# Edge products straight from PSUM, one-hots moved to ScalarE, the tile index innermost

**Trace summary.** The page is one execution under the profiler, slowest core; times in us unless marked ns, Lnnn a source line. Parts: engine busy times, 40 slices in busy tenths (PEclk is TensorE's granted clock), DMA queues, the critical chain, the costliest instruction groups (busy, mean ns, idle before and its releaser), DMA issues.

```text
span 3642.7 us, 77785 instructions
## 1 busy us (share of the span) xinstructions
PE 2856.3 (78%) x21301; PEld 1950.8 (54%) x21301; DVE 3344.0 (92%) x5965; ACT 2555.5 (70%) x3957; POOL 2780.6 (76%) x2359
## 2 busy tenths in 40 slices
PE   5777777777688878888778888878877888878787
PEld 3445555454455555555555555555555555555554
DVE  6998899999799999999989999999998999999998
ACT  4666565666477777777767777777776777777776
POOL 5778878777377777777767777777776777777775
PEclk8999998999798898889989888998888988998998
DMA  7443333333222222222112222222212222222221
GB/s 135 118 115 113 113 116 114 116 115 116 61 52 49 51 51 49 50 53 49 49 46 49 49 51 51 49 49 52 51 41 55 49 49 50 53 49 49 52 51 30
DMA packets 234480, 242.82 MB, mean 67 GB/s; under 512 B 70072, under 2 KB 156794, under 8 KB 234324
## 3 DMA queue, kind: packets, MB, share of 16 engines
q1 hardware_dynamic: 158404, 186.59, 17.5%
q0 software_dynamic: 75488, 54.16, 8.3%
q10 hardware_dynamic: 560, 1.81, 0.2%
HBM read 200.22 MB, written 42.10 MB: 67 GB/s over the span
## 4 chain that ended last, share of the span: by engine, by line
POOL 64%; issue 21%; DVE 9%; DMA 3%; PE 2%; DVEq 1%; SPq 0%; ACT 0%; ACTq 0%
POOL xg L306 55%; POOL yg L306 8%; DMA yg<-y_table,idx_dst 2%; DVE spread L496 2%; DVE prod L449 1%; PE acc L902 1%; DVE msg L468 1%; DMA hi_all<-hi_rows 1%; DVE cols_new L384 1%; DVE onehot L486 1%; DVE prod L438 0%; DVE x_masked L394 0%; DVE rest L475 0%; DVE prod L610 0%; DVE src_pairs L536 0%
## 5 line engine op out<-in xcount | busy, mean ns | idle before, releaser
L306 POOL DMA_INDIRECT xg<-node_table,idx_src x1764 | 2059.3, 1167 | 629.3 <-issue 536.7
L902 PE MATMUL acc<-onehot,spread 128*128 128x392 bf16 x9408 | 1777.6, 350 | 214.2 <-DVE spread L496 214.2
L902 PEld LDWEIGHTS acc<-onehot,spread 128*128 128x128 bf16 x9408 | 955.7, 104 | 923.9 <-DVE spread L496 231.0
L701 ACT ACTIVATE dist<-iota,neg_hi 128x392 bf16<-128x392 f16 x1960 | 1042.6, 609 | 10.4 <-issue 10.4
L306 POOL DMA_INDIRECT yg<-y_table,idx_dst x588 | 719.3, 1223 | 204.9 <-issue 166.4
L468 DVE TENSOR_REDUCE msg<-prod 128x128 f32<-128x2048 f32 (+1 forms) x392 | 787.3, 2008 | 0.0
L847 PE MATMUL w_ps<-w_now,ea 112*128 112x256 bf16 x2352 | 382.4, 292 | 491.0 <-ACT prod L729 490.9
L708 ACT ACTIVATE onehot<-dist 128x1960 bf16<-128x1960 bf16 x392 | 719.4, 1835 | 37.8 <-PE acc L902 4.7
L438 DVE TENSOR_TENSOR prod<-prod,xg 128x1024 f32<-128x1024 f32 x588 | 693.4, 1219 | 2.4 <-DMA xg<-node_table,idx_src 2.4
L729 ACT ACTIVATE prod<-w_ps 128x1024 f32<-128x1024 f32 x588 | 590.9, 1005 | 7.0 <-PE w_ps L847 6.9
L496 DVE TENSOR_TENSOR spread<-dst_pairs,parts 128x1024 bf16<-128x1024 bf16 x882 | 577.5, 683 | 0.0
(11 more groups left out here) (126 smaller groups left out, 1518.2 us busy)
## 6 DMA issues: line engine op xcount, KB each, us to landing
cols_now<-one_hot_columns SPq DMA_DIRECT2D x294, 196.0 KB
ea<-edge_parts SPq DMA_DIRECT2D x294, 192.0 KB, 2.4
xg<-node_table,idx_src POOLq DMA_INDIRECT x1764
one_hot_columns<-cols_new SPq DMA_DIRECT2D x50, 392.0 KB
hi_all<-hi_rows SPq DMA_DIRECT2D x50, 196.0 KB
yg<-y_table,idx_dst POOLq DMA_INDIRECT x588
edge_parts<-yh SPq DMA_DIRECT2D x147, 64.0 KB
lo_all<-lo_rows SPq DMA_DIRECT2D x100, 64.0 KB
```

The lines of the kernel that those rows point to most:

```text
L306: pool.indirect_dma_start(out=to[:, b, t * width:(t + 1) * width], out_offset=None, in_=rows, in_offset=bass.IndirectOffsetOnAxis(ap=idx[w ...
L701: ins = nc.scalar.activation(dist[:, t - first, :], iota[:], ACT.Abs, bias=neg_hi[:, bass.ds(local * G + t, 1)])
L902: last = nc.tensor.matmul(acc[:, 0:HI], spread[:, b, n, t * P:(t + 1) * P], onehot[:, b, t, :], start=False, stop=end and k == 2 and t == ...
```

**Starting point.**

| what | value |
|---|---|
| time, median of 3 (lowest, highest) | 3645.97 us (3644.41, 3648.46) |
| profiled execution, its span | 3644.84 us, 3642.7 us |
| granted TensorE clock, share of full | 0.895 |
| busy over the span: PE, VectorE, ScalarE, GpSimd | 78%, 92%, 70%, 76% |
| busy in 1900 to 2400 us (a layer): PE, VectorE, ScalarE, GpSimd | 407.28, 474.22, 382.50, 396.99 us |
| two groups of a layer, from the pick at 2200.24 us to that at 2217.97 us | 17.73 us |
| VectorE idle ahead of the pick, every second group (issue) | 0.55 us |
| gathers in a layer: shortest, median, longest | 940, 945, 1972 ns, and 0.30 us between two |
| gathers of the first pass, mean of 588 | 1223 ns |
| busy in 100 to 900 us (first pass): PE, VectorE, ScalarE, GpSimd | 609.48, 723.04, 482.86, 640.15 us |

**Reference program.**

```python
def _nnconv(x, src, dst, edge_attr, Wn, bn, Wr, b, n_nodes):
    w = jax.nn.relu(edge_attr @ Wn + bn).reshape(E, f_in, f_out)
    msg = jnp.einsum('ei,eio->eo', x[src], w)
    sums = jax.ops.segment_sum(msg, dst, num_segments=n_nodes)
    cnt = jax.ops.segment_sum(jnp.ones((E,), dtype=x.dtype), dst, num_segments=n_nodes)
    aggr = sums / jnp.maximum(cnt, 1.0)[:, None]
    return aggr + x @ Wr + b
```

**Change tried.**

- The products of a layer read PSUM directly: `scalar_tensor_tensor` computes max(w, 0) times the gathered row, in four pieces of 512 elements. `evacuate` is gone; the matmuls of `weights` wait for the products instead of the copies.
- In the layers ScalarE makes all eight one-hots of a group; in the first pass VectorE makes two instead of three.
- The tile index is the innermost one in products, messages, parts, masks and spreads. One mask instead of three is made per group and kind, and the scatter's weights are read with a step of 8 elements (16 bytes).
- Nodes are counted in the first layer, by eight matmuls more per group with the mask as weights; `crow` and `ccol` are gone from the first pass.
- In the first pass ScalarE copies the edge features to PSUM, and the products read them there. The low part is made later, in a function of its own. The two buffers of the fetch share one PSUM bank. The loop over the layers is written out on VectorE and TensorE.

```diff
-FIRST_ACT_TILE = (3, 3)
+FIRST_ACT_TILE = 2
...
             def products(g, u, b, h):
...
-                dve.wait_ge(S["evac_done"], upto(g - GROUPS, 2, h + 1))
-                view = prod[:, b, h * HALF * FF:(h + 1) * HALF * FF].rearrange("p (t o i) -> p t o i", o=F, i=F)
-                nc.vector.tensor_tensor(
-                    view, view, xg[:, b, h * HALF * F:(h + 1) * HALF * F].rearrange("p (t i) -> p t i", i=F)
-                    .unsqueeze(2).broadcast_to([P, HALF, F, F]), ALU.mult).then_inc(S["prod_done"], 1)
+                dve.wait_ge(S["w_done"], upto(g - GROUPS, 2, h + 1))
+                for k in range(2):
+                    t = h * HALF + k * 2
+                    ins = nc.vector.scalar_tensor_tensor(
+                        out=prod[:, b, :].rearrange("p (o x) -> p o x", o=F)[:, :, t * F:(t + 2) * F],
+                        in0=w_ps[h][:, k * 512:(k + 1) * 512].rearrange("p (o x) -> p o x", o=F), scalar=0.0,
+                        in1=xg[:, b, t * F:(t + 2) * F].unsqueeze(1).broadcast_to([P, F, 2 * F]),
+                        op0=ALU.max, op1=ALU.mult)
+                ins.then_inc(S["prod_done"], 1)
...
-                shape = [P, G, LO, F // 2, 2]
+                shape = [P, LO, F, G]
                 nc.vector.tensor_tensor(
-                    spread[:, b, n, :].rearrange("p (t a o two) -> p t a o two", a=LO, o=F // 2, two=2),
-                    pairs.rearrange("p (t a two) -> p t a two", a=LO, two=2).unsqueeze(3).broadcast_to(shape),
-                    parts[:, b, n, :].rearrange("p (t o two) -> p t o two", o=F // 2, two=2).unsqueeze(2).broadcast_to(shape),
+                    spread[:, b, n, :].rearrange("p (a o t) -> p a o t", a=LO, o=F),
+                    mask.rearrange("p (a t) -> p a t", a=LO).unsqueeze(2).broadcast_to(shape),
+                    parts[:, b, n, :].rearrange("p (o t) -> p o t", o=F).unsqueeze(1).broadcast_to(shape),
                     ALU.mult).then_inc(S["s_ready"], 1)
...
@@ VectorE @@
             def layer_group(g, u, local, b, behind=True):
                 pick(g, local, b)
                 if behind:
-                    spread_part(g - 1, 1 - b, 0, dst_pairs_of(local - 1))
+                    low_part(g - 1, 1 - b)
+                    spread_part(g - 1, 1 - b, 0, mask_of(1, local - 1))
                 sum_picks(g, b)
                 if behind:
-                    spread_part(g - 1, 1 - b, 2, dst_pairs_of(local - 1))
-                    spread_part(g - 1, 1 - b, 1, dst_pairs_of(local - 1))
+                    spread_part(g - 1, 1 - b, 1, mask_of(1, local - 1))
+                    spread_part(g - 1, 1 - b, 2, mask_of(1, local - 1))
                 products(g, u, b, 0)
                 products(g, u, b, 1)
-                one_hots(g, local, b, range(FIRST_ACT_TILE[1]))
                 reduce_group(g, b, S["hi_part"], F)
                 split_message(g, b, msg, S["red_done"], upto(g, 1, 1))
...
@@ ScalarE @@
             def layer_group(g, local, b, behind=True):
-                evacuate(g, b, 0)
                 if behind:
                     copy_high(g - 1, 1 - b, msg, S["red_done"], upto(g, 1, 0))
                     copy_mid(g - 1, 1 - b)
-                evacuate(g, b, 1)
-                one_hots(g, local, b, FIRST_ACT_TILE[1])
+                one_hots(g, local, b, 0)
...
@@ TensorE @@
             def weights(g, u, b):
...
-                    pe.wait_ge(S["evac_done"], upto(g - GROUPS, 2, h + 1) - 2)
+                    pe.wait_ge(S["prod_done"], upto(g, 2, h + 1) - 2)
...
             def fetch(g, u, b):
...
-                pe.wait_ge(S["pick_prod"], upto(g - GROUPS, 1, 0) - 1)
+                pe.wait_ge(S["pick_prod"], upto(g - GROUPS, 1, 0))
...
+            def scatter(g, local, b, k, end=False):
...
+                if k == 1:
+                    mask = masks[:, bass.ds(local * (2 * LO * G) + LO * G, LO * G)].rearrange("p (a t) -> p a t", a=LO)
                     for t in range(G):
-                        last = nc.tensor.matmul(acc[:, 0:HI], spread[:, b, n, t * P:(t + 1) * P], onehot[:, b, t, :],
-                                                start=False, stop=end and k == 2 and t == G - 1)
+                        nc.tensor.matmul(q0[0:LO, 0:HI], mask[:, :, t], onehot[:, b, t, :],
+                                         start=False, stop=end and t == G - 1)
+                for n in range(3):
+                    pe.wait_ge(S["s_ready"], upto(g, 3, n + 1))
+                    columns_of = spread[:, b, n, :].rearrange("p (x t) -> p x t", t=G)
+                    for t in range(G):
+                        last = nc.tensor.matmul(acc[:, 0:HI], columns_of[:, :, t], onehot[:, b, t, :],
+                                                start=False, stop=end and n == 2 and t == G - 1)
```

More of the change, by code:

```diff
@@ L100, in gnn_kernel @@
         neg_hi = sb("neg_hi", [P, TILES])
[L101 to L105, removed]
+        masks = sb("masks", [P, GROUPS * 2 * LO * G], bf16)
         ys = sb("ys", [P, CH1])
@@ L145, in gnn_kernel @@
         whi, wmid, wlow = (w_split[:, n * LAYERS * FF:(n + 1) * LAYERS * FF] for n in range(3))
[L146 to L148 removed]
+        dist = sb("dist", [P, G, HI], bf16)
         x0_t = sb("x0_t", [P, HI])
@@ L167, in gnn_kernel @@
         v_n, d_n, sq_n = u_n, us_n, agg_n
+        counts = sb("counts", [LO, HI])
+        lane_rows = sb("lane_rows", [LO, P])
         sum_n = sb("sum_n", [QUARTER, 32])
         std_n = sb("std_n", [QUARTER, 32])
-        rc_s = sb("rc_s", [QUARTER, 32])
-        rc_n = sb("rc_n", [QUARTER, 4 * P])
         tab_n = sb("tab_n", [QUARTER, 4 * P])
@@ L178, in gnn_kernel @@
         q1 = pb("q1", [P, 512])
-        fetched_ps = (cnt, q1)
+        ea0_ps = (q0, cnt)
         names = """loads_late bdt_in iota_in idx_src_in idx_dst_in zeroed prep prod_done red_done
-            silu_done s_ready oh_dve oh_act dist_done w_done evac_done scat_done cnt_oh cnt_mm y_mm x_in
+            silu_done s_ready oh_dve oh_act dist_done w_done  scat_done   y_mm x_in
             y_copied y_written ys_in y_high y_sub1 y_mid y_sub2 y_out table_written
@@ L326, in _ @@
         def _(dve):
-            for n, k in (("prod_done", 4), ("red_done", 2), ("s_ready", 6), ("oh_dve", 2), ("cnt_oh", 2), ("pick_prod", 2),
+            for n, k in (("prod_done", 4), ("red_done", 2), ("s_ready", 6), ("oh_dve", 2), ("pick_prod", 2),
                          ("picked", 2), ("x_mask_done", 2), ("rest_done", 2)):
@@ L429, in _ @@
             mask_x(0, 0, 0)
+            first_view = [prod[:, b, 0:G * ROW_Y].rearrange("p (o t j) -> p o t j", o=F, t=G) for b in range(2)]
             def products(g, u, b, h):
@@ L435, in products, with multiply @@
                     dve.wait_ge(S["picked"], upto(g - GROUPS, 1, 1))
-                dve.wait_ge(S["evac_done"], upto(g - GROUPS, 2, h + 1))
-                view = prod[:, b, h * HALF * FF:(h + 1) * HALF * FF].rearrange("p (t o i) -> p t o i", o=F, i=F)
-                nc.vector.tensor_tensor(
-                    view, view, xg[:, b, h * HALF * F:(h + 1) * HALF * F].rearrange("p (t i) -> p t i", i=F)
-                    .unsqueeze(2).broadcast_to([P, HALF, F, F]), ALU.mult).then_inc(S["prod_done"], 1)
+                dve.wait_ge(S["w_done"], upto(g - GROUPS, 2, h + 1))
[7 more added lines that the diff above has]
+                ins.then_inc(S["prod_done"], 1)
             def first_products(g, u, b):
-                dve.wait_ge(ea0_in[b], u * 16 + 16)
-                dve.wait_ge(S["red_done"], upto(g, 1, 1) - 1)
-                def multiply(rows, first, last):
+                dve.wait_ge(S["ea0_copied"], g + 1)
+                def multiply(rows, at, first, last):
                     w = last - first
                     return nc.vector.tensor_tensor(
-                        prod[:, b, first * ROW_Y:last * ROW_Y].rearrange("p (t o j) -> p t o j", o=F, j=F_EDGE0),
+                        first_view[b][:, :, first:last, :].rearrange("p o t j -> p t o j"),
                         rows.rearrange("p (t o j) -> p t o j", o=F, j=F_EDGE0),
-                        ea0_now[:, b, first * F_EDGE0:last * F_EDGE0].rearrange("p (t j) -> p t j", j=F_EDGE0)
+                        at[:, first * F_EDGE0:last * F_EDGE0].rearrange("p (t j) -> p t j", j=F_EDGE0)
                         .unsqueeze(2).broadcast_to([P, w, F, F_EDGE0]), ALU.mult)
@@ L488, in one_hots, with spread_part @@
                 ins.then_inc(S["oh_dve"], 1)
-            def spread_part(g, b, n, pairs):
+            def spread_part(g, b, n, mask):
                 ready, count = ((S["hi_part"], g + 3), (S["mid_part"], g + 3), (S["low_done"], g + 1))[n]
@@ L494, in spread_part, with mask_of, spread_group @@
                 dve.wait_ge(S["scat_done"], upto(g, 1, 0) - 1)
-                shape = [P, G, LO, F // 2, 2]
+                shape = [P, LO, F, G]
                 nc.vector.tensor_tensor(
-                    spread[:, b, n, :].rearrange("p (t a o two) -> p t a o two", a=LO, o=F // 2, two=2),
```

(136 more changed lines are left out.)

41 lines of the change are left out of this document (11 added, 30 removed).

**Outcome.** New time over old: 1.0099, so slower.

The changed kernel took 3682.83 us, the median of four runs (3679.71 to 3684.66), beside 3646.57 us for the kernel before: a ratio of 1.0099, with a 95% interval of 1.0081 to 1.0116. It is slower by 1%, though VectorE's busy share fell from 92% to 84%.

The account below looks back on a forecast made before the run. VectorE was taken to bound the layers, about 8.86 us per group of eight tiles, and held-up gathers the first pass. 3646 - 150 - 60 + 10 gave about 3445 us, range 3350 to 3570 us.

Parts of the forecast that it names:

- 150 us saved in the layers: Three layers: VectorE's group falls from about 8.86 to 8.35 us, net about -0.5 us, 150 us over 294 groups.
- 60 us saved in the first pass: First pass: count one-hots, two of three masks and the products' SBUF operand go, saving 0.6 us per group, 60 us.
- 10 us added by the counts: First layer: counts add about 1.4 us per group on TensorE, which may cost some 10 to 20 us; summed as 10.
- What the forecast said of gathers: First pass: it is paced by gathers (2.41 us) held up by chains of two-operand VectorE work.
- ScalarE with all eight one-hots and two short copies: Layers: ScalarE drops the evacuation, makes eight one-hots, 8 x 0.53 + 2.9 + 0.6, about 7.8 us, just under VectorE.
- VectorE sets the pace: Three layers: VectorE, busy 474 of 500 us, is the first limit; GpSimd is close behind.
- The four fused products: Layers, VectorE: four fused 512-element operations out of PSUM, 0.66 us each, take 2.65 us against 2.3 us for two now.
- 8.35 us was forecast: Layers: time per group of eight tiles after the change, against about 8.86 us before.
- The way to a slower kernel: Scatter on TensorE: weight loads of 0.3 us make it 7.2 us, TensorE about 9.9 us per group, kernel near 3950 us.
- Fused products at 0.8 us each: Layers, VectorE: alternative case in which slower fused products leave the layers about level.

**Why the prediction was wrong.**

The forecast was 3445 us: 150 us saved in the layers, 60 us saved in the first pass, 10 us added by the counts. The kernel took 3682.83 us.

**The step that failed is the first pass.** It was forecast to shrink by 60 us because it is paced by gathers that VectorE's two-operand work holds up, and that work gets less. It grew by 164.4 us (from 943.5 to 1107.9 us), and this is the main cause of the measured outcome. The forecast counted the work that engines gain and lose, and did not ask when the input of the one added operation arrives. The copy of the edge features to PSUM runs on ScalarE one group ahead of its use; the load it reads is issued by the sync engine only behind the six stores that close a group, 4.9 us after the first of them (512.79 to 517.73 us), and lands 3 us later. Before, VectorE read the same data in SBUF only 6.6 us after the load's issue, and waited for nothing:

```profile
510.88 0.34 SPq L264 DMA_DIRECT2D ea_now<-in_ea  x1
...
517.45 1.01 DVE L449 TENSOR_TENSOR prod<-yg,ea_now 128x512 f32<-128x512 f32 x2
```

Now ScalarE waits 388.9 us in 49 copies, with the middle part, the spreads and the next stores in line behind it: two groups take 21.7 us instead of 18.2 us, and 49 x 3.5 us is about the whole difference. The runs show it from both sides. With the copies kept and only their load issued ahead of the stores the kernel took 3441.68 us and the pass ended at 868.3 us; with the copies taken out it took 3466.24 us; with the copies alone put into the kernel before, that one took 3931.47 us.

**What the forecast said of gathers held.** With the copies kept and the load moved ahead, the mean of the first pass's 588 gathers fell from 1223 ns before to 1097 ns. That is 74 us in all, and the pass is 75.2 us shorter than before, against 60 us forecast. With the features read from SBUF the mean was 1145 ns and the pass 52.3 us shorter, so the copies gain some 23 us once nothing waits for them. In the changed kernel itself the gathers are faster too, 1065 ns, but they no longer set the end.

That the kernel with the load moved, 3441.68 us, comes within 4 us of the forecast is partly luck: its first pass shrank by 75.2 us instead of 60 us, and all that follows by 125.2 us instead of the 140 us that the forecast gives for the layers and the counts together.

**The layers came out at -129.5 us, with the pieces partly mis-sized.** The one-hots did leave VectorE, and ScalarE with all eight one-hots and two short copies (4.20 + 2.82 + 0.62 = 7.64 us, forecast 7.8 us) stayed under it. That VectorE sets the pace shows in the middle of the second layer (2100 to 2600 us), where gathers waited 47.4 us for its products. In the kernel before it is less sure than the forecast took it to be: there the gathers followed one another with only their issue between them, 397.0 us of work and 103.3 us of issue in 500 us, so GpSimd showed no gap either, and no run tells the two apart. The four fused products cost 2.47 us, less than the 2.65 us forecast. Left out were the pick (VectorE's product of the fetched rows with their mask), which now reads its mask with a step and went from 425 to 617 ns, and its wait for the fetch on TensorE, 0.58 us in some groups. The change also lets a fetch start only after the pick of the group just ahead, where before it could start a group earlier. Two groups of the second layer, from pick to pick (2201.89, 2210.26, 2218.92 us), took 8.37 and 8.66 us, where 8.35 us was forecast; the longer one is the one that ends with such a wait. What the slower pick or the later fetch costs alone was not tried.

**The counts had the wrong sign.** They were to cost 10 to 20 us in the first layer. That layer is the fastest of the three, 829.7 us against 842.7 and 849.9 us, and in one run that issued them in all layers the second and third were faster by 18.5 and 20.7 us. From 2100 to 2600 us, in the second layer, TensorE's granted clock is 1.00 with them and 0.94 without, and VectorE's pick does not wait for the fetch, where it waited 11.3 us without them. A group takes 8.17 instead of 8.38 us there (367 and 358 gathers in 500 us, six to a group), and that wait, 0.19 us a group, is nearly all of the difference.

**The way to a slower kernel was another one than named.** The forecast feared that a weight load read with a step of 16 bytes takes 0.3 us instead of 0.16 us, which would make the scatter set the pace. The loads did get slower, a median of 144 instead of 98 ns, but they stay hidden under matmuls whose starts lie some 170 ns apart: the 24 loads of a group take 3.85 us, as before (3.80 us). The 0.16 us were this spacing, and not the time of a load. Fused products at 0.8 us each, which would have left the layers level, did not happen either; their mean is 0.69 us.

**What to carry to other kernels.**

When a change adds an operation to an in-order engine, price its wait as well as its work: ask who issues its input, what stands ahead of that issue in the queue, and what stands behind the operation in its own engine's program. A prefetch by one stage needs its load moved forward by one stage too; here moving one DMA issue ahead of the stores was worth 241 us. And look at the stage that the change touches in passing as closely as at the one it is made for.

**What the hardware showed that was not expected.**

More matmuls made a layer faster, in the one run that tried it. From 2100 to 2600 us, in the changed kernel's second layer, TensorE is busy 419.89 us at a granted clock of 0.94, a mix of its two levels of 1.2 and 2.4 GHz; with eight more matmuls per group it is busy 485.46 us at 1.00. Two fetches of 24 matmuls in the changed kernel show what the levels are worth. One, after a single idle gap of 0.58 us, took 1.50 us at a granted clock of 1.00 (2207.7 to 2209.1 us). The next, after gaps of 1.20 and 0.58 us around a short burst of matmuls, took 2.62 us at 0.55 (2216.0 to 2218.5 us):

```profile
2207.79 1.50 PE L842 MATMUL cnt<-tab_parts,cols_now 98*128 98x128 bf16 x24
...
2214.48 0.61 PE L830 MATMUL w_ps<-w_now,ea 112*128 112x256 bf16 x4 [1.20 <-DVE prod L430]
...
2215.67 0.61 PE L830 MATMUL w_ps<-w_now,ea 112*128 112x256 bf16 x4 [0.58 <-DVE prod L430]
...
2216.12 2.62 PE L842 MATMUL cnt<-tab_parts,cols_now 98*128 98x128 bf16 x24
```

The Trainium skill, page "TensorE: Matmul & The Clock Gate", section "Part 1: The HAM clock gate", says that the clock is gated by how busy the engine has recently been; the trace agrees, with these numbers.

Reading with a step of 16 bytes made TensorE's weight loads slower: a load of 128 bf16 columns went from a median of 98 to one of 144 ns (shortest, median and longest; before, then after):

```profile
L902 PEld LDWEIGHTS acc<-onehot,spread x9408: 94/98/153, 52.9 to 3629.3; 128*128 128x128 bf16 x196
L885 PEld LDWEIGHTS acc<-onehot,spread x9408: 140/144/174, 52.0 to 3663.5; 128*128 128x128 bf16 x196
```

VectorE's pick, whose output and PSUM operand have the same shape as before, went from a mean of 425 to one of 617 ns. That the step of 16 bytes in its mask is what slows it is only argued; no run takes the step back. The Trainium skill, page "SBUF — State Buffer", section "Door 1: The DMA port swizzle", says that SBUF has 16-byte lines and that an access that crosses to a new line pays; the trace agrees for the weight loads, 46 ns each. The same passage puts the step that costs nothing at up to 8 bf16 elements, and here a step of 8 did cost.
